# The second layer's two convolutions, second skip and residual as one pipeline over chunks, with the norms' coefficients made every four chunks

**Trace summary.** One profiled execution on the slowest core, in us unless ns is written; L12 is line 12 of the kernel. 1 busy time (PEld: TensorE's weight loads), 2 busy tenths in 40 slices (PEclk: granted clock), 3 DMA queues, 4 the chain that ended last, 5 costly groups with the idle time before them and its releaser, 6 DMA issues. The chain is left out here.

```text
span 2377.7 us, 51544 instructions
## 1 busy us (share of the span) xinstructions
PE 1851.4 (78%) x14100; PEld 1386.1 (58%) x14100; DVE 1671.5 (70%) x4126; ACT 1558.8 (66%) x3843; POOL 595.9 (25%) x653
## 2 busy tenths in 40 slices
PE   3999638677778999999979699000878887689898
PEld 2666427677766999999557477000346633246643
DVE  5777787799966888887445477776568388357446
ACT  2777413377778888887757487764766564576776
POOL 1555241155520000000600000033246421136411
PEclk9999869799999999999989799555999999799999
DMA  4000100300000000000000011432212133222057
GB/s 160 1 0 0 55 0 0 142 1 0 0 1 0 1 0 0 0 0 1 0 1 0 14 66 62 128 97 64 111 75 84 49 124 124 82 88 89 30 181 243
DMA packets 65010, 123.37 MB, mean 52 GB/s; under 512 B 10673, under 2 KB 13745, under 8 KB 63281
## 3 DMA queue, kind: packets, MB, share of 16 engines
q1 hardware_dynamic: 60624, 121.51, 14.7%
q10 hardware_dynamic: 4320, 1.09, 0.2%
HBM read 63.85 MB, written 58.72 MB: 52 GB/s over the span
## 5 line engine op out<-in xcount | busy, mean ns | idle before, releaser
L1369 PE MATMUL bank<-l_pt,X 128*128 128x128 f32 x2176 | 265.7, 275 | 0.0
L1303 DVE SCALAR_TENSOR_TENSOR X<-X 128x256 f32<-128x256 f32 x544 | 227.2, 479 | 45.8 <-ACT X L1332 45.7
L1369 PEld LDWEIGHTS bank<-l_pt,X 128*128 128x128 f32 x2176 | 254.3, 192 | 0.0
L1332 ACT ACTIVATE X<-X 128x256 f32 (+1 forms) x544 | 231.9, 500 | 3.3 <-PEq L1184 3.3
L1482 ACT ACTIVATE l_q<-X,l_pt 128x128 f32 (+1 forms) x384 | 157.2, 482 | 31.9 <-POOL l_q L1736 20.6
L1119 PE MATMUL bank<-X,l_q 128*128 128x128 f32 x1280 | 158.3, 280 | 12.6 <-DVE l_q L1040 10.5
L1119 PEld LDWEIGHTS bank<-X,l_q 128*128 128x128 f32 x1280 | 149.7, 194 | 15.4 <-DVE l_q L1040 10.8
L1411 POOL TENSOR_TENSOR Y<-Y,X 128x512 f32 x32 | 39.9, 1267 | 465.3 <-ACT X L1446 465.3
L1040 DVE SCALAR_TENSOR_TENSOR l_q<-X,l_q 128x256 f32<-128x256 f32 x288 | 148.1, 576 | 3.3 <-ACT l_q L1145 3.3
L2115 PE MATMUL bank<-l_ws_parts,l_pj_high 64*128 64x256 f32 x1024 | 126.7, 307 | 29.6 <-POOL l_pj_low L2100 13.3
L1358 PE MATMUL bank<-c_eye,X 128*128 128x128 f32 x1088 | 142.9, 275 | 5.6 <-DVE X L1303 5.6
(11 more groups left out here) (307 smaller groups left out, 5101.8 us busy)
## 6 DMA issues: line engine op xcount, KB each, us to landing
chunks_kept<-l_nz_x SPq DMA_DIRECT2D x64, 256.0 KB, 2.0
gates_kept<-l_pj_g SPq DMA_DIRECT2D x64, 256.0 KB, 2.0
l_ot_x<-chunks_kept SPq DMA_DIRECT2D x64, 256.0 KB, 3.4
l_ot_g<-gates_kept SPq DMA_DIRECT2D x64, 256.0 KB, 3.8
X<-in_x SPq DMA_DIRECT2D x4, 2048.0 KB, 14.4
x_kept<-Y SPq DMA_DIRECT2D x8, 1024.0 KB, 10.6
chunks_kept<-l_q SPq DMA_DIRECT2D x32, 256.0 KB, 2.0
l_q<-chunks_kept SPq DMA_DIRECT2D x32, 256.0 KB, 2.6
```

Of the source, the lines that this page charges most:

```text
L1303: last = dve.scalar_tensor_tensor(out=values[:, g % 2, n, :], in0=t.xs_flat[:, ds(2 * p + 1, 1), :].rearrange("p a n -> p (a n)"), scalar= ...
L1332: ins = act.activation(values[:, g % 2, n, :], t.xs_flat[:, ds(2 * p, 1), :].rearrange("p a n -> p (a n)"), ACT.Identity, scale=t.v[:, ds( ...
L1369: mm = pe.matmul(m.ps[4 + 2 * par + b][:, 0:N], v_sb[:, g % 2, b, n * P:(n + 1) * P], t.pt[:, b, 4 * g + n, :], start=(g == 0 and n == 0), ...
```

**Starting point.**

| | before |
|---|---|
| time, median of 3 runs | 2385.57 us (2381.46 to 2386.14) |
| the profiled execution: time, span | 2379.5 us, 2377.7 us |
| mean granted TensorE clock, share of full | 0.913 |
| PE busy | 1851.4 us (78%) |
| DVE busy | 1671.5 us (70%) |
| ACT busy | 1558.8 us (66%) |
| POOL busy | 595.9 us (25%) |

**Reference program.**

```python
def spectral_conv(x, w):          # per image
    X = rfft2(x)                  # kept: 32 rows x 33 columns of modes
    return irfft2(X[kept] * w)

# the last part of L1; inorm: mean and variance over one image
a   = inorm(attention) * attn_w + attn_b
h0  = inorm(a) * norm2_w + norm2_b
h1  = gelu(inorm(spectral_conv(h0, m0)) + m0_skip * h0)
h2  = inorm(spectral_conv(h1, m1)) + m1_skip * h1
out = inorm(h2) * mon_w + mon_b + a     # + the layer's input x1
```

**Modification.** The two calls of `convolve`, `second_skip`, `second_residual` and the `norm_columns` between them become one function, `transforms`, fully unrolled over 49 slots. In slot c chunk c is in the first convolution, chunk c-5 in the preparation and gelu, chunk c-6 in the second convolution, chunk c-11 in the skip and chunk c-17 in the residual. Moments go to small tiles; in every fourth slot ("event") DVE, PE and POOL make the coefficients of 4 chunks for each of the three norms, with an inverse root by bit shift and three Newton steps instead of ACT's square root. The forward and inverse column products are made per batch half, with 64 rows of weights. The first convolution reads Y unscaled, its output norm takes the scale in (`a2q`); the gelu applies scale and shift by image; the gelu output stays in SBUF (eight buffers of a chunk) instead of DRAM; the skip and the residual sums run on POOL. Single PSUM banks serve both convolutions, and X holds the first result, then the second.

```diff
--- before.py
+++ after.py
...
+    c["fw_b"] = np.concatenate([fw[b, :, :, :, b].reshape(W, -1) for b in range(B)], 0)
+    c["iw_b"] = np.tile(iw[:, :, 0, 0].reshape(C, W), (2, 1))
...
-def convolve(nc, m, t, s, table, first):
...
-def second_skip(nc, m, t, s):
...
-def second_residual(nc, m, t, s):
...
+LAG_PREPARE, LAG_SECOND, LAG_SKIP, LAG_FINAL = 5, 6, 11, 17
+SLOTS = NCH + LAG_FINAL
+KINDS = 3
+
+
+def first_of(c):
+
+    return c + max(0, min(c, NCH) - LAG_SECOND)
+
+
+def second_of(c):
+
+    return c + min(c + LAG_SECOND + 1, NCH)
+
+
+def transforms(nc, m, t, s):
...
+    u_banks, z_bank, mode_bank = m.ps[0:2], m.ps[2], m.ps[3][:, 0:B * ROWS * NS]
+    avg_bank = u_banks[0][:, 320:320 + 2 * NI]
+    outs = [m.banks[:, 4 + 2 * par:6 + 2 * par, 0:2 * N] for par in range(2)]
...
+    def event_of(slot):
+        return slot // 4 if slot % 4 == 0 and 4 <= slot <= NCH + 12 else 0
+
+    def group(event, kind):
+
+        start = 4 * event - (4, 11, 16)[kind]
+        low, high = max(start, 0), min(start + 4, NCH)
+        at = (kind * 4 + low - start) * ROWS
+        return (low, high - low, slice(at, at + (high - low) * ROWS)) if low < high else None
...
+            def columns(c, par):
+                item = second_of(c) if par else first_of(c)
+                if par:
+                    pe.wait_ge(s.g, c + 1)
+                if item:
+                    pe.wait_ge(s.u_sb, 2 * item)
+                if not par and event_of(c - 1):
+                    pe.wait_ge(s.ev_read, event_of(c - 1))
+                source = by_image(g[:, c % 8]) if par else by_image(chunk(m.Y, c))
+                for r in range(ROWS):
+                    for b in range(B):
+                        half = slice(b * W, (b + 1) * W)
+                        mm = pe.matmul(u_banks[b][:, r * 2 * NU:(r + 1) * 2 * NU], source[half, r, :], k["fw_b"][half, :],
+                                       start=True, stop=True)
+                mm.then_inc(s.u, 1)
+
+            def modes(c, par):
+                item = second_of(c) if par else first_of(c)
+                pe.wait_ge(s.u_sb, 2 * item + 2)
+                if item:
+                    pe.wait_ge(s.scaled, item)
+                u = u_sb[:, par].rearrange("p b r (i s) -> p i (b r) s", i=2)
+                for i, part in enumerate("ri"):
+                    mm = pe.matmul(mode_bank, k["fin_" + part][:, :], u[:, i, :, 0:NS], start=(i == 0), stop=(i == 1))
+                mm.then_inc(s.modes, 1)
+
+            def rows(c, par):
+                item = second_of(c) if par else first_of(c)
+                pe.wait_ge(s.scaled, item + 1)
+                if item:
+                    pe.wait_ge(s.z_sb, item)
+                for b in range(B):
+                    for q in range(2):
+                        at = slice((2 * b + q) * H, (2 * b + q + 1) * H)
+                        for pair in range(2):
+                            for part in range(2):
+                                rows_of = slice((2 * pair + part) * 32, (2 * pair + part + 1) * 32)
+                                mm = pe.matmul(z_bank[rows_of, at], scaled[:, par, b, 2 * pair + q, 1 - part:NS - part],
+                                               k["ih"][:, part * H:(part + 1) * H], start=True, stop=True)
+                mm.then_inc(s.z, 1)
+
+            def outputs(c, par):
+                item = second_of(c) if par else first_of(c)
+                pe.wait_ge(s.z_sb, item + 1)
+                pe.wait_ge(s.b_done if par else s.a_done, c)
+                for q in range(2):
+                    for pair in range(2):
+                        b, half = (q + pair) % 2, slice(pair * W, (pair + 1) * W)
+                        mm = pe.matmul(m.ps[4 + 2 * par + pair][b * W:(b + 1) * W, 0:2 * N], k["iw_b"][half, :],
+                                       z_sb[half, par, b * 2 * N:(b + 1) * 2 * N], start=True, stop=True)
+                mm.then_inc(s.b_out if par else s.a_out, 1)
+
+            columns(0, 0)
+            modes(0, 0)
+            for c in range(SLOTS):
+                second = c - LAG_SECOND
+                if has(second):
+                    columns(second, 1)
+                if has(c):
+                    rows(c, 0)
+                if event_of(c):
+                    pe.wait_ge(s.u_sb, 2 * (second_of(second) + 1 if has(second) else first_of(c) + 1 if has(c) else 2 * NCH))
+                    pe.wait_ge(s.ev_cols, event_of(c))
+                    pe.matmul(avg_bank, k["avg64"][:, :], cols.rearrange("p a n -> p (a n)"), start=True, stop=True) \
+                      .then_inc(s.ev_avg, 1)
+                if has(second):
+                    modes(second, 1)
+                if has(c):
+                    outputs(c, 0)
+                if has(c + 1):
+                    columns(c + 1, 0)
+                if has(second):
+                    rows(second, 1)
+                if has(c + 1):
+                    modes(c + 1, 0)
+                if has(second):
+                    outputs(second, 1)
...
+            def take_columns(c, par):
+                item = second_of(c) if par else first_of(c)
+                act.wait_ge(s.u, item + 1)
+                for b in range(B):
+                    act.copy(u_sb[:, par, b].rearrange("p r u -> p (r u)"), u_banks[b][:, 0:ROWS * 2 * NU]).then_inc(s.u_sb, 1)
+
+            def take_rows(c, par):
+                item = second_of(c) if par else first_of(c)
+                act.wait_ge(s.z, item + 1)
+                act.copy(z_sb[:, par], z_bank[:, :]).then_inc(s.z_sb, 1)
+
+            def weigh(c):
+
+                act.wait_ge(s.coef, (c + 16) // 4)
+                if c >= 2:
+                    act.wait_ge(s.f_done, c - 1)
+                for r in range(ROWS):
+                    at = c * ROWS + r
+                    ins = act.activation(w[:, c % 2, r * N:(r + 1) * N], m.X[:, at * N:(at + 1) * N], ACT.Identity,
+                                         scale=al[:, at:at + 1], bias=bt[:, at:at + 1])
+                ins.then_inc(s.f_w, 1)
+
+            def gelu(c):
+                act.wait_ge(s.pre, c + 1)
+                if c >= 8:
+                    act.wait_ge(s.t_sum, c - 7)
+                for r in range(ROWS):
+                    at = c * ROWS + r
+                    ins = act.activation(g[:, c % 8, r * N:(r + 1) * N], pre[:, c % 2, r * N:(r + 1) * N], ACT.Gelu,
+                                         scale=a3[:, at:at + 1], bias=be[:, at:at + 1])
+                ins.then_inc(s.g, 1)
+
+            take_columns(0, 0)
+            for c in range(SLOTS):
+                second = c - LAG_SECOND
+                if has(second):
+                    take_columns(second, 1)
+                if has(c):
+                    take_rows(c, 0)
+                if has(c - LAG_FINAL):
+                    weigh(c - LAG_FINAL)
+                if has(second - 1) and (second - 1) % 2 == 0:
+                    act.wait_ge(s.b_bn, second)
+                    act.copy(by_pair(chunk(m.X, second - 1)), outs[1]).then_inc(s.b_done, 1)
+                if has(c + 1):
+                    take_columns(c + 1, 0)
+                if has(second):
+                    take_rows(second, 1)
+                if has(c - LAG_PREPARE):
+                    gelu(c - LAG_PREPARE)
+                if has(c):
+                    act.wait_ge(s.a_bn, c + 1)
+                    act.copy(by_pair(chunk(m.X, c)), outs[0]).then_inc(s.a_done, 1)
...
+            def skip_term(c):
+
+                pool.wait_ge(s.coef, (c + 11) // 4)
+                pool.wait_ge(s.g, c + 1)
+                if c:
+                    pool.wait_ge(s.t_sum, c)
+                pool.tensor_tensor(by_image(skip), by_image(g[:, c % 8]), spread_over(p2, c), ALU.mult).then_inc(s.t_skip, 1)
+                pool.wait_ge(s.t_skip, c + 1)
+                pool.wait_ge(s.b_done, c + 1)
+                pool.tensor_tensor(chunk(m.X, c), chunk(m.X, c), skip, ALU.add).then_inc(s.t_sum, 1)
+
+            def residual(c):
+
+                if c >= 2:
+                    pool.wait_ge(s.f_done, c - 1)
+                pool.tensor_tensor(by_image(total[:, c % 2]), by_image(chunk(m.Y, c)), spread_over(t.a1, c), ALU.mult) \
+                    .then_inc(s.f_part, 1)
+                pool.wait_ge(s.f_part, c + 1)
+                pool.wait_ge(s.f_in[c % 4], 16 * (c // 4 + 1))
+                pool.tensor_tensor(total[:, c % 2], total[:, c % 2], x_in[:, c % 4], ALU.add).then_inc(s.f_sum, 1)
+
+            def coefficients(event):
+
+                pool.wait_ge(s.ev_root, event)
+                both = slice(0, 2 * 4 * ROWS)
+                step(pool, pool.tensor_tensor(root[:, both], raised[:, both], y[:, both], ALU.mult))
+                first, second, third = (group(event, kind) for kind in range(KINDS))
+                if first:
+                    c, n, at = first
+                    wide = [P, n * ROWS]
```

(228 more changed lines are left out.)

68 lines of the change are left out of this document (10 added, 58 removed).

**After the run.** New time over old: 1.0019, so close to no change.

| | before | changed |
|---|---|---|
| time, median | 2384.72 us (2380.32 to 2388.15, 20 runs) | 2389.26 us (2376.84 to 2393.96, 20 runs) |
| ratio | | 1.0019, 95% interval 1.0010 to 1.0028 |
| profiled span | 2377.7 us | 2387.3 us |
| mean granted clock | 0.913 | 0.904 |
| PE, DVE busy | 1851.4, 1671.5 us | 1891.5, 1652.0 us |

The kernel is 0.1 to 0.3% slower. In the profiled executions the pipeline runs from 1206.9 to 1652.6 us, 445.7 us; the four passes that it replaces ran from 1202.9 to 1645.6, 442.7 us. The forecast for it was 339.

What follows compares the result with a forecast made beforehand. All four engines were taken as nearly level, 8.8 us a full slot; 27, 35, 48, 132, 45, 44 and 8 us made a 339 us stage against 440, about 100 us less: 2290 us, range 2250 to 2335.

Steps and rivals of the forecast that it cites:

- The passes were serial: Stage of four passes: they run one behind the other with waits for coefficients, some 440 us, so the gain is overlap.
- 8.8 us for a full slot: Slots with all work in flight: PE at most 8.2 us, DVE about 8, single banks and in-order handoffs, hence 8.8.
- all four engines nearly level: In a full slot: DVE 8 us, ACT about 7, POOL 5.1 plus coefficients, PE at most 8.2.
- half-height products: Column products in both convolutions: PE's 8.2 us for two chunks would be less if these overlap.
- 15 full slots at 8.8 (132 us): Middle of the 49-slot pipeline, all work in flight: 132 us of the stage's 339.
- late coefficients: Coefficients of every fourth slot: the loss of about 100 us was to be less something for their lateness.
- 347 ns an operation: DVE's four preparing operations in a slot, priced at 347 ns within DVE's 8 us.
- 6 slots at 4.5 (27 us): Start of the pipeline, with the first convolution alone: 27 us.
- 6 slots at 7.5 and 11 at 4 (89 us): End of the pipeline: 6 slots without the first convolution (45 us), then 11 draining (44 us).
- the first seventeen slots: Before the full slots: 6 with the first convolution alone (27 us), 5 with both (35), 6 with the skip (48).
- the 8 us set aside for start and end: Allowance of 8 us, beside the 49 slots, to start and end the stage.
- The way to slower: PE held at the 0.50 clock: 26 slots with both convolutions at 13 us, stage 462, kernel about 2405 us; chance 0.05.

**Why the prediction was wrong.**

The prediction was 2290 us, in a range of 2250 to 2335, with 0.93 for faster; the kernel measured 2389, 0.2% slower than before. The direction was wrong.

**The main cause.** In every fourth slot, where new coefficients are made (the event), the engines, each of which takes its work in program order, stop for one another. DVE's last sum waited 6.33 us for a residual on POOL that needed no new coefficient but stood in POOL's order behind coefficients and skip. Then POOL's backlog ran beside DVE and slowed its preparation, which reads two tensors in SBUF, from 1.12 to 4.55 us; PE idled 10.3 us behind both. Four slots took 45.8 us, not 35. With the residual moved ahead the kernel took 2362 us, with POOL's reads taken away instead 2360, with both 2315 (the kernels without reads have memsets in place of the skip and residual terms). The two together cost 75 us of the 99 by which the forecast missed, and a group of four slots fell to 33.7 us, 8.4 a slot.

**What held.** The passes were serial, with PE idle at a granted clock of 0.50 in the last two; that reading stands. The estimate of 8.8 us for a full slot left room for the work: away from an event a full slot took 8.1 us, and with order and reads mended the fifteen full slots took some 128 us against 132 forecast. (The prediction called all four engines nearly level. POOL was not, by its own 5.1 us beside 8.2 for PE: in the full slots it was busy 5.4 us each, PE 8.4, DVE 8.0, ACT 6.3.) PE needed about 4.05 us a chunk, as the 4.1 of the pass before had it; the twice as many matmuls did not lengthen it, and the column products took 1.11 us a chunk at full clock, against 1.09 before, so half-height products gave nothing there.

**The step that failed: 15 full slots at 8.8 (132 us), with late coefficients at next to nothing.** They took 169. The prediction gave late coefficients "something", in effect some 5 us for the whole stage (2385 less 101 is 2284, and it said 2290), and did not work it out. It added the busy time of each engine in a slot and a margin for handoffs, but did not walk through the event's slot in the order of each engine's program. Walked through, the diff says it: POOL's loop has coefficients, skip, residual; DVE's has the last sum at the slot's end; so the sum waits for inverse roots, eleven small POOL operations and four large ones. A length for it was at hand: in the residual pass of the kernel before, one large POOL operation took 1.27 us, and four are already 5 us.

**Prices beside another engine.** The preparation was priced at 347 ns an operation, read from a pass in which POOL was idle; it took 547 in the mean, and 344 again once POOL read nothing. The last sum took 1071 ns and then 686. That is (547-344) x 128 + (1071-686) x 32 = 38 us of DVE's time in a stage of 445. The trace before had a hint: in the residual pass, the one pass with POOL at work, the operation of the same shape had a mean of 449 ns:

```profile
L1747 DVE SCALAR_TENSOR_TENSOR Y<-Y,l_pt,l_q 128x128 f32 x128 | 50.2, 449 | 5.0 <-POOL l_q L1736 5.0
```

This looks like a lock rather than a sharing: DVE's four operations took 4.55 us, 1.14 each, in step with POOL's of 1.04 to 1.27, while POOL's barely lengthened, and bn_stats, which reads one tensor, kept its 0.85 us for four images read from SBUF. The Trainium skill, SBUF — State Buffer, section "Who interferes with whom", says that a DVE instruction with two SBUF inputs contends with a GpSimd instruction that reads SBUF, and not with one that only writes; the runs agree, with 4.55 us beside reading operations and 1.12 beside memsets.

**The start: 6 slots at 4.5 (27 us).** They took 52. In this stretch the granted clock was 0.63 in the mean: PE came out of an idle stretch of 11.8 us at 0.50 and, waiting three times within each slot (0.5 to 0.8 us each), had it until about 1230 us, and wholly again between 1250 and 1260. With extra matmuls into an unused bank in these slots the granted clock was 1.00 from 1220 us on and the kernel took 2381 us, 8 less. Even at full clock a slot took 5.95 us: its steps (columns, copy, modes, scaling, rows, copy, outputs) follow each other with little overlap, and PE idled 2.0 us of it. So 4.5 was too low at either clock.

**The end: 6 slots at 7.5 and 11 at 4 (89 us).** They took 128. With order and reads mended they took 103, so 25 of the 39 us more have the same two causes. PE's granted clock was 0.50 to 0.53 there; how much of the other 14 us it costs was not measured. Of the 75 us in all, 41 fall on the fifteen full slots, 25 on these and 8 on the seventeen at the start. With both mended the stage still took 370 us against 339 forecast: the first seventeen slots are 30 us over their 110, these 14 over, the full ones 4 under, and the 8 us set aside for start and end are not needed.

**The way to slower.** The prediction named, at a chance of 0.05, a PE held at 0.50 throughout, and 2405 us for it. The clock did fall to 0.50 in stretches after an event, but behind PE's idle time there: at one event PE's products took some 2.3 us longer for it, of the 14 us that the two slots lost, and the full slots between events ran at 1.00. With order and reads mended the full slots had 0.97 in place of 0.84, and the kernel 0.916 to 0.924 in place of 0.900 to 0.910. So the clock was not where the loss began, but it enlarged it, and the 75 us contain this part.

**What to carry to other kernels.**

Before a software pipeline is priced by busy time per slot, take its rarest slot and walk through it engine by engine, in program order: work that needs nothing new must not stand behind work that waits. Price an operation with two SBUF inputs by a row in which GpSimd was reading too, or give DVE work that reads one tensor. Work that one engine could have done while it stood still is lost twice when it is done later beside its neighbour.

**What was not expected of the hardware.**

- DVE's scalar_tensor_tensor of 128 x 128 f32 took 0.28 us alone (four in 1.12) and 1.14 us beside POOL's tensor_tensor (four in 4.55); beside POOL's memset of 512 columns (0.52 us) it kept 0.28. DVE's tensor_tensor of 512 columns took 0.68 and 1.44.
- More matmuls made the kernel faster: 48 of 128 columns added in the first six slots gained 8 us, with a granted clock of 1.00 from 1220 us on where it had been 0.50.
- Sixteen half-height column products (64 rows) took 1.11 us at full clock, as long as eight of full height with twice the columns (1.09).
